# Spreading half of V of the second graph attention by SBUF-to-SBUF transfers in place of GpSimd copies

### What is the reference?

```python
def _gat_attention(self_feat, cond_adj, label_bias, Wq, bq, Wk, bk, Wout, bout):
    kv = self_feat[:, :ng]                                   # ng = 20
    qh = (self_feat @ Wq.T + bq).reshape(B, N, H, dh)        # H = 16, dh = 8
    kh = (kv @ Wk.T + bk).reshape(B, ng, H, dh)
    aff = jnp.einsum('bnhd,bmhd->bnhm', qh, kh) * (1.0 / np.sqrt(dh))
    aff = jnp.where(cond_adj[:, :, None, :] > 0, aff, NEG) + label_bias[:, :, None, :]
    w = jax.nn.softmax(aff, axis=-1)
    out_t = jnp.einsum('bnhm,bmf->bnhf', w, kv)
    out = jnp.einsum('bnhf,hgf->bnhg', out_t, Wout) + bout.reshape(H, F // H)

x = _L0(x)        # a mask on features, chosen by a score
x = _L1(x)        # attention with 16 heads of 8, then an MLP          (attention 0)
output = self_feat + _gat_attention(d=0) + _gat_attention(d=1)       # (attentions 1 and 2)
x = x + relu(output)
x = _L3(x)        # attention with one head, then an MLP
```

### What was edited?

For attention 2, GpSimd spreads the first two of the four batches of a tile (BY_POOL = 2), and SyncE's queue spreads the other two with 2 x 4 transfers a chunk from SBUF to SBUF. vb's axes change from (T, BT) to (BT, T). The waits before the product follow. The orders in TURNS are new for all engines, with two V stages a chunk fewer on GpSimd; and the semaphores of GpSimd's inverse roots and sums are put together into one per chunk.

```diff
+BY_POOL = 2
-    "pool": [..., *_parts("v1", 4), *_parts("v2", 4), ("ysum", 0), ...],
+    "pool": [..., *_parts("v1", 4), *_parts("v2", 2), ("ysum", 0), ...],

 TURNS = {
...
-    "pool": "s10s320011 01013s2222 0313s32s00 0s00030022 2211221122 0303313121 0213313321 3331021312 30",
+    "pool": "ss01230s01 0111022332 2s3031s203 0s00011212 2010210132 0333113221 3232303123 3102",
 }

-        vb = [per_chunk(f"vb{a}_", [P, T, BT, J, VW]) for a in range(2)]
+        vb = [per_chunk(f"vb{a}_", [P, BT, T, J, VW]) for a in range(2)]

-        def expand_values(eng, a, c, b4, r):
+        def value_block(a, c, b4, r):
             src = vS[buf(a)][c][S * b4:S * b4 + S, :, :].rearrange("p t (j d) -> p t j d", j=J)
-            return eng.tensor_copy(vb[buf(a)][c][S * r:S * r + S, :, b4, :, DH * r:DH * r + DH],
-                                   src[:, :, :, DH * r:DH * r + DH])
+            return (vb[buf(a)][c][S * r:S * r + S, b4, :, :, DH * r:DH * r + DH],
+                    src[:, :, :, DH * r:DH * r + DH])

         @block.sync
...
+            sp.wait_ge(zeroed, 1 + NC)
+            for c in CH:
+                sp.wait_ge(v_in[c], 3)
+                for b4 in range(BY_POOL, BT):
+                    for r in range(R):
+                        sp.dma_start(*value_block(2, c, b4, r)).then_inc(vb_dma[c], 16)

         @block.gpsimd
...
-                        expand_values(pool, int(name[-1]), c, i, r).then_inc(vb_pool[c], 1)
+                        pool.tensor_copy(*value_block(int(name[-1]), c, i, r)).then_inc(vb_pool[c], 1)

             def values(a, h, c):
-                    pe.wait_ge(vb_pool[c], BT * R * (a + 1))
+                    pe.wait_ge(vb_pool[c], R * (BT * (a + 1) if a < 2 else 2 * BT + BY_POOL))
+                    if a == 2:
+                        pe.wait_ge(vb_dma[c], 16 * R * (BT - BY_POOL))
...
-                                vb[buf(a)][c][:, t, b4, j, :], start=True, stop=True)
+                                vb[buf(a)][c][:, b4, t, j, :], start=True, stop=True)
```

More of the change, by code:

```diff
@@ L81 @@
             *_parts("stats3", 2), ("apply3", 0), *_parts("mod3", 2), ("res3", 0)],
-    "pool": [("rstd0", 0), *_parts("v0", 4), ("rstd1", 0), *_parts("v1", 4), *_parts("v2", 4), ("ysum", 0), ("ysum", 1), ("rstd2", 0), ("rstd3", 0), ("b2", 0)],
+    "pool": [("rstd0", 0), *_parts("v0", 4), ("rstd1", 0), *_parts("v1", 4), *_parts("v2", 2), ("ysum", 0), ("ysum", 1), ("rstd2", 0), ("rstd3", 0), ("b2", 0)],
 }
@@ L248, in build @@
          inverse, bqs_done, mcol_done, part_done, band_set, zeroed, selTb_done, l3w_act, spin_set, lnr_done,
-         films_mm, films_done, ld_wc, qself_mm, qself_in) = (sem(n) for n in (
+         stored, films_mm, films_done, ld_wc, qself_mm, qself_in) = (sem(n) for n in (
              "const_set", "score_mm", "score_in", "clip_set", "ln_done", "keys_done", "dve_step",
@@ L253, in build @@
              "mcol_done", "part_done", "band_set", "zeroed", "selTb_done", "l3w_act", "spin_set", "lnr_done",
-             "films_mm", "films_done", "ld_wc", "qself_mm", "qself_in"))
+             "stored", "films_mm", "films_done", "ld_wc", "qself_mm", "qself_in"))
         (turned, qkv_mm, logits, pt_mm, pv_mm, up_mm, down_mm, one_mm,
@@ L258, in build @@
          x_ready, var_done, xn_done, xm_done, v_in, sub_done, y_done, side,
-         rstd_done, vb_pool, pool_add, stored) = (sems(n) for n in (
+         vb_pool, vb_dma, pool_did) = (sems(n) for n in (
              "turned", "qkv_mm", "logits", "pt_mm", "pv_mm", "up_mm", "down_mm", "one_mm",
@@ L262, in build @@
              "x_ready", "var_done", "xn_done", "xm_done", "v_in", "sub_done", "y_done", "side",
-             "rstd_done", "vb_pool", "pool_add", "stored"))
+             "vb_pool", "vb_dma", "pool_did"))
         turned_at = _ordinals("mask", "x0", "gate0", "x1", "gate1", "self", "x2", "x3")
@@ L268, in build @@
         side_at = _ordinals("gate0", "gate1", "zsel", "p3")
-        add_at = _ordinals("bout", "both", "b2")
+        pool_at = _ordinals("rstd0", "rstd1", "bout", "both", "rstd2", "rstd3", "b2")
         def colof(name, i=0):
@@ L316, in _ @@
                 sp.wait_ge(x_ready[c], 6)
-                sp.dma_start(ov[:, T * c:T * c + T, :], xres[c][:, :, :]).then_inc(stored[c], 16)
-            for c in CH:
-                sp.wait_ge(stored[c], 16)
+                sp.dma_start(ov[:, T * c:T * c + T, :], xres[c][:, :, :]).then_inc(stored, 16)
+            sp.wait_ge(stored, 16 * NC)
         @block.gpsimd
@@ L368, in inverse_root @@
                 pool.wait_ge(var_done[c], n + 1)
-                pool.tensor_tensor(rstd[c][:, :], var[c][:, :], half[:, :], ALU.pow).then_inc(rstd_done[c], 1)
-                pool.wait_ge(rstd_done[c], n + 1)
+                pool.tensor_tensor(rstd[c][:, :], var[c][:, :], half[:, :], ALU.pow).then_inc(pool_did[c], 1)
+                pool.wait_ge(pool_did[c], pool_at[f"rstd{n}"])
             def set_flags(a, c):
-                flags = vb[a][c][:, :, :, :, R * DH:].rearrange("p t b j r -> p (t b j) r")
+                flags = vb[a][c][:, :, :, :, R * DH:].rearrange("p b t j r -> p (b t j) r")
                 return pool.tensor_copy(flags, band[:, MEMBERS:MEMBERS + R].unsqueeze(1)
@@ L396, in stage @@
                                        rowb[:, 3, :].unsqueeze(1).to_broadcast([P, T, D]), ALU.add)\
-                        .then_inc(pool_add[c], 1)
-                    pool.wait_ge(pool_add[c], add_at["b2"])
+                        .then_inc(pool_did[c], 1)
+                    pool.wait_ge(pool_did[c], pool_at["b2"])
                 elif (name, i) == ("ysum", 0):
@@ L403, in stage @@
                     bb = bout[:, :].unsqueeze(1).to_broadcast([P, T, D])
-                    pool.tensor_tensor(v0, v0, bb, ALU.add).then_inc(pool_add[c], 1)
-                    pool.wait_ge(pool_add[c], add_at["bout"])
+                    pool.tensor_tensor(v0, v0, bb, ALU.add).then_inc(pool_did[c], 1)
+                    pool.wait_ge(pool_did[c], pool_at["bout"])
                 elif (name, i) == ("ysum", 1):
@@ L409, in stage @@
                     f1 = y[1][c][:, :, :, :, :].rearrange("p t h j d -> p (t h j d)")
-                    pool.tensor_tensor(f0, f0, f1, ALU.add).then_inc(pool_add[c], 1)
-                    pool.wait_ge(pool_add[c], add_at["both"])
+                    pool.tensor_tensor(f0, f0, f1, ALU.add).then_inc(pool_did[c], 1)
+                    pool.wait_ge(pool_did[c], pool_at["both"])
                 elif name == "bout":
@@ L660, in apply_norm @@
             def apply_norm(n, c):
-                dve.wait_ge(rstd_done[c], n + 1)
+                dve.wait_ge(pool_did[c], pool_at[f"rstd{n}"])
                 for t in range(T):
@@ L834, in stage @@
                     dve.wait_ge(turned[c], turned_at["self"])
-                    dve.wait_ge(pool_add[c], add_at["both"])
+                    dve.wait_ge(pool_did[c], pool_at["both"])
                     at[c]["rel"] = step(
@@ L854, in stage @@
                 elif name == "res3":
-                    dve.wait_ge(pool_add[c], add_at["b2"])
+                    dve.wait_ge(pool_did[c], pool_at["b2"])
                     residual(b_lo, down_mm, 2, c)
```

### What did one profiled run look like?

The page is one execution under the profiler, slowest core; times in us unless marked ns, Lnnn a source line. Parts: engine busy times, 40 slices in busy tenths (PEclk is TensorE's granted clock), DMA queues, the critical chain, the costliest instruction groups (busy, mean ns, idle before and its releaser), DMA issues.

```text
span 158.2 us, 5534 instructions
## 1 busy us (share of the span) xinstructions
PE 133.6 (84%) x2190; PEld 105.1 (66%) x2190; DVE 128.0 (81%) x439; ACT 99.8 (63%) x210; POOL 79.1 (50%) x260
## 2 busy tenths in 40 slices
PE   7999589888975999997999997794699448989992
PEld 4888448666544777775878785573487337669891
DVE  0478898999999999997556947998998999699711
ACT  3593699999688948756799897671254200374340
POOL 3075325878845202483658878888854131202800
PEclk9999956999999999999999999999659985899999
DMA  4999400000000000000000000000000000000004
GB/s 139 305 404 300 177 6 2 6 0 4 4 0 4 0 0 6 0 0 4 0 6 0 4 4 4 4 2 4 6 4 2 4 0 0 0 2 4 0 0 133
DMA packets 4634, 6.11 MB, mean 39 GB/s; under 512 B 704, under 2 KB 3936, under 8 KB 4480
## 3 DMA queue, kind: packets, MB, share of 16 engines
q1 hardware_dynamic: 3872, 5.47, 10.3%
q10 hardware_dynamic: 736, 0.30, 0.7%
HBM read 5.24 MB, written 0.52 MB: 36 GB/s over the span
## 4 chain that ended last, share of the span: by engine, by line
DVE 38%; PE 33%; POOL 19%; issue 7%; ACT 1%; POOLq 0%; DVEq 0%
POOL vb L289 17%; PE bank L883 6%; PE bank L1027 5%; PE bank L942 4%; PE bank L1014 3%; DVE pr L727 3%; DVE st L644 3%; DVE mx L723 3%; PE bank L987 2%; PE bank L952 2%; DVE edgeb L590 2%; DVE y L747 2%; PE bank L944 2%; PE bank L893 2%; DVE xm L682 2%
## 5 line engine op out<-in xcount | busy, mean ns | idle before, releaser
L289 POOL COPY vb<-vS 32x64 f32<-32x64 f32 x192 | 50.3, 262 | 17.5 <-DVE vS L691 6.3
L369 POOL TENSOR_TENSOR rstd<-var,half 128x2 f32<-128x2 f32 x16 | 11.6, 725 | 40.9 <-DVE var L652 20.4
L473 ACT ACTIVATE kx<-bank,kbias,cst 128x160 f32<-128x160 f32 (+1 forms) x48 | 21.0, 531 | 0.0
L987 PE MATMUL bank<-cst,pr 128*128 128x128 f32 x96 | 16.0, 304 | 3.6 <-ACT pr L483 3.3
L483 ACT ACTIVATE pr<-pr 128x320 f32<-128x320 f32 (+1 forms) x24 | 12.0, 520 | 9.3 <-DVE pr L727 9.2
L493 ACT ACTIVATE pr<-bank,col 128x256 f32<-128x256 f32 x32 | 13.2, 475 | 5.7 <-PE bank L1014 5.7
L987 PEld LDWEIGHTS bank<-cst,pr 128*128 128x128 f32 x96 | 11.7, 154 | 6.6 <-ACT pr L483 4.4
L487 ACT ACTIVATE kx<-bank 128x512 f32<-128x512 f32 x24 | 14.0, 598 | 3.0 <-PE bank L987 3.0
L463 ACT ACTIVATE qT<-bank,bqs 128x256 f32<-128x256 f32 x16 | 7.7, 479 | 12.8 <-PE bank L944 12.7
L974 PE MATMUL bank<-kx,qT 32*32 32x80 f32 (+1 forms) x768 | 12.9, 249 | 3.1 <-issue 1.3
L974 PEld LDWEIGHTS bank<-kx,qT 32*32 32x32 f32 x768 | 9.2, 104 | 6.1 <-issue 4.7
(11 more groups left out here) (168 smaller groups left out, 327.0 us busy)
## 6 DMA issues: line engine op xcount, KB each, us to landing
adjs<-in_adj SPq DMA_DIRECT2D x1, 1408.0 KB, 11.5
w3s<-in_w SPq DMA_DIRECT2D x1, 1024.0 KB, 7.5
w1s<-in_w SPq DMA_DIRECT2D x1, 768.0 KB, 8.7
w2s<-in_w SPq DMA_DIRECT2D x1, 512.0 KB, 9.1
out<-xres SPq DMA_DIRECT2D x4, 128.0 KB, 2.0
w1s<-in_w SPq DMA_DIRECT2D x1, 384.0 KB, 5.4
xin<-in_x SPq DMA_DIRECT2D x2, 128.0 KB, 2.8
xin<-in_x ACTq DMA_DIRECT2D x2, 128.0 KB, 3.1
```

Of the source, the lines that this page charges most:

```text
L289: return eng.tensor_copy(vb[buf(a)][c][S * r:S * r + S, :, b4, :, DH * r:DH * r + DH], src[:, :, :, DH * r:DH * r + DH])
L369: pool.tensor_tensor(rstd[c][:, :], var[c][:, :], half[:, :], ALU.pow).then_inc(rstd_done[c], 1)
L473: last = act.activation(kx[i][c][:, :, r, 0:kn], b_hi[c][:, 0:CB * kn].rearrange("p (b k) -> p b k", k=kn), ACT.Identity, bias=kbias[:, a, ...
L987: last = pe.transpose(bank[c][i][:, P * g:P * g + P], w[c][:, i, g, :, :].rearrange("p r k -> p (r k)"), ident)
```

### How long did it take before?

| | |
|---|---|
| time, median of 3 runs | 160.26 us (160.17 to 160.81) |
| the profiled execution's own time | 159.94 us |
| its span | 158.2 us |
| mean granted TensorE clock | 0.935 |
| TensorE busy | 133.6 us (84%) |
| VectorE busy | 128.0 us (81%) |
| ScalarE busy | 99.8 us (63%) |
| GpSimd busy | 79.1 us (50%) |
| DMA | 6.11 MB, 4634 packets |

### Faster or slower?

The edit saved 4.2% of the run time.

The changed kernel takes 153.16 us (median of 4 runs, 152.61 to 154.23) against 160.21 us for the kernel before beside it: a ratio of 0.9575, 95% interval 0.950 to 0.965, or 7.0 us less. The profiled execution took 153.44 us, its span is 151.6 us.

The account below looks back on a forecast made before the run. The prediction took GpSimd's V copies as the bound from about 80 to 107 us, with other engines limiting the gain to some 6.5 us. Taking a bit less than half: 160.3 - 3.0 = 157.3 us, range 153.5 to 161.5.

Parts of the forecast that it names:

- GpSimd's copies bound the stretch from 80 to 108 us: GpSimd, 80.32 to 107.25 us: the chain stays almost wholly there; V copies are 17% of it, more than any other line.
- about 9.6 us of its work leaves: GpSimd: 32 of 192 copies go, at 0.3 us each with gap, 9.6 us if all lie in this stretch.
- The tail keeps its length: End of the kernel: the tail was claimed to stay as long as before, so no gain there.
- of at most 6.5 us that can be squeezed out of the stretch, a bit less than half comes: 3.0 us: 80 to 116 us: VectorE busy 29.3 of 36 us, TensorE about as long; at most some 6.5 us, 3.0 us taken.
- The other term that missed: Relief of GpSimd by 32 V copies fewer: claimed to bring 3.0 us.
- The transfers should be there in time: Last V, evacuated at about 97 us: eight transfers and landing done by 108 us, so products should not wait.
- The price, 0.4 to 1.1 us a transfer: The added transfers: 8192 pieces at 24 to 67 ns cost 12 to 34 us on 16 engines, 0.4 to 1.1 us each.
- The way to the other side: Transfers of one queue don't overlap: 32 take 64 us, kernel about 168 us; slower by over 0.5% had chance 0.20.
- The other doubt: New order of work: one that suits the chip less could eat the gain; no size or chance of its own.

### Why was the prediction wrong?

The main cause: relief and order only work together. Under the old orders of work, taking 32 V copies off GpSimd moved little (with the transfers issued in the order in which their V is ready: 159.46 us, ratio 0.9978; issued for the chunks 0, 1, 2, 3: 159.83 us, 0.9914; with neither copies nor transfers: 159.04 us, 0.9926), 0.3 to 1.4 us. The new orders alone brought 2.2 us (157.91 us with all copies on GpSimd, ratio 0.9876). Both together brought 7.0 us (153.16 us against 160.21). Some 3.5 to 4.5 us thus belong to neither of the two by itself.

Point by point:

- **GpSimd's copies bound the stretch from 80 to 108 us, and about 9.6 us of its work leaves.** The amount was right over the whole span: busy time fell by 9.8 us (79.1 to 69.3). From 80 to 116 us it fell by only 6.1 us (29.2 to 23.1, 101 to 76 instructions), as not all of the 32 copies lay there. Nor did the copies end at 107 us, where the row that was read ended with its window: the last eight of the kernel before ran from 113.9 to 116.7 us.

```profile
113.93 2.81 POOL L289 COPY vb<-vS 32x64 f32<-32x64 f32 x8
```

  The bound was only half of it. The chain ran through GpSimd, but in the old order VectorE and TensorE, each of which takes its steps in a fixed order, came to the same steps at nearly the same times. With GpSimd relieved, and the old order kept, the last chunk left the graph attention at 124.00 us where it had at 123.86, and the chain ran through VectorE (47%) and TensorE (39%) instead. GpSimd waited up to 6.7 us for VectorE. The Trainium skill, in "Perfetto Trace Analysis", section "Identifying the Most-Contended Engine", says to optimize the engine with the highest occupancy first; GpSimd had the lowest of the four, 50%. In the old order the runs bear that out, with 0.2 to 0.9%; in the new order relief of that same engine was worth 4.7 us, so the rule read over the whole span would have passed by most of this gain. Its next section, "Optimization Strategy", speaks of regimes whose contended engine changes, and in the stretch from 80 to 116 us GpSimd was as busy as VectorE, 29.2 and 29.3 of 36 us.
- **The tail keeps its length; of at most 6.5 us that can be squeezed out of the stretch, a bit less than half comes: 3.0 us.** This is the step that failed. The prediction took the new order as neutral and looked for the gain inside the stretch. Of that gain 1.0 us came: the last chunk left the graph attention at 122.84 us where it had at 123.86. The tail behind it shrank from 34.34 to 28.76 us, 5.6 of the 6.6 us of span. It is the new order that does this: with the new order and all copies on GpSimd the tail is 28.98 us, with the old order and the transfers 34.50 us. The new order does 4.0 us of VectorE's last-layer work for the earlier chunks (22 instructions) before the last chunk comes out; the other 1.6 us are time in which VectorE has no work in the tail (10.1 us before, 8.6 after). TensorE's clock is a rival for a part of this: the granted clock of the tail was 0.90 before and 1.00 after, and 0.10 x 34.34 = 3.4 us is the most that this can be. The traces speak for less. With the old orders and the transfers issued in the order 0, 1, 2, 3 the tail's clock was only 0.85 and the tail no longer for it, 33.99 us; and of the four executions of the new order with all copies on GpSimd the two at a mean clock of 0.934 and 0.935 took 157.87 and 158.21 us, the two at 0.956 took 157.46 and 157.96. No run sets the clock by itself. The other term that missed is the relief: the 3.0 us put on it were 0.3 to 1.4 us under the old orders and 4.7 us under the new.
- **What the relief adds to that.** Under the new order more stands before the last chunk's way out: the early last-layer work, and the preparation of the last chunk's edge bias, some 2.5 us of VectorE that the old order had done before 80 us. From 80 us to the last chunk's way out VectorE has 40.5 us of work with all copies on GpSimd and 40.7 with the change, against 36.3 in the kernel before; but it stands without work for 6.6 us in the first case and for 2.2 in the second (7.6 in the kernel before). So the relief lets VectorE put the new order's work where it used to wait. With GpSimd still making all copies, TensorE waited 2.23 us for them at 116.6 us and the last chunk came out at 127.12 us; with 32 of them gone, at 122.84. That is 4.3 us, and the times differ by 4.7 us. So the order shortens the tail, and the relief keeps the tail from starting later.
- **The transfers should be there in time.** Right: with them 153.16 us, with neither them nor their copies 153.73 us. The price, 0.4 to 1.1 us a transfer for its 256 pieces, holds the measured 0.65 us from one to the next, but by luck, for it was made up of the wrong terms. The pieces were overestimated: queue q1's packet time rose from 10.3% of 16 x 158.2 us to 13.6% of 16 x 151.6 us, so 69 us for 8,704 more packets, 8 ns each where 24 to 67 ns were put in. What was left out is the issue: 0.61 us of SyncE for a transfer and up to 1.47 us for some, 0.65 us from one to the next in most cases, so a chunk's eight took 5.4 to 6.3 us to issue and 1.9 us more to land. The Trainium skill, in "DMA: Bandwidth & Descriptors", section "Anatomy of one DMA — SWDGE (gpsimd) path", puts the fixed cost of a transfer that GpSimd issues at about 2.0 us, most of it completion. The 1.9 us to landing here, with SyncE as issuer, are of that size, and no run splits them; transfers issued one after another overlap them.
- **The way to the other side: transfers of one queue don't overlap.** They do: the 32 took 34.7 us from the first issue to the end of the last, and not 64; some 11 us of it went between the chunks, waiting for V. A nearby danger was seen, at no price: with the old order and transfers issued in the chunk order 0, 1, 2, 3 SyncE stood waiting for chunk 1 while chunk 2's V was ready, and TensorE waited 2.43 us, yet with that order of the transfers put right the kernel was no faster (159.46 us, ratio 0.9978, against 159.83 us, 0.9914). The other doubt, that the new order might suit the chip less, was wrong: it was worth 1.2% by itself.

What stays open: which engine's part of the new order shortens the tail, as the orders were only tried as a whole; and how much of the 1.6 us is the clock's.

### What carries over to other kernels?

When an engine on the chain is relieved in a kernel whose engines work through fixed orders, first ask what the others' orders would do with the time: if they reach the same steps at the same moments, as here, little moves until the orders are drawn up anew, and then the gain can come far behind the place of the change, in the tail. Judge a change that comes with a new schedule as two changes, and price all four combinations. Small transfers between SBUF addresses are a way to take work off a busy engine if the consumer of eight of them is some 8 us away and they are issued in the order in which their data is ready.

### What did the runs show of the hardware?

- A transfer of 256 pieces of 32 bytes from SBUF to SBUF held SyncE's issue for 0.61 us (median; 0.59 to 1.47) and landed 1.9 us after its issue, as soon as a store of 128 KB did (2.0 us in the kernel before).
- Such a piece took about 8 ns of packet time, a third of the cheapest packet of before (24 ns in q10, of 400 bytes on average).
- The order of vb's axes changed neither the copy (231 and 230 ns, medians) nor, measurably, the kernel (ratio 0.9965, 0.992 to 1.001).
- The granted clock of TensorE in the tail was 0.85 to 0.90 in the five traces with the old orders and 0.97 to 1.00 in the three with the new ones. In the kernel before it fell to its lower level, half of full speed (1.2 in place of 2.4 GHz), twice behind 80 us: it was 0.57 from 112 to 120 us, and again 0.57 from 128 to 136. In the four us ahead of each fall TensorE had been busy for 2.0 and 1.8 us. In the changed kernel it fell once there, 0.57 from 116 to 124 us, with 1.8 us busy in the four ahead. So the 1.00 of the changed kernel from 80 to 116 us, against 0.95 before, comes in part from where that window ends.
